# Second attention: first weight splits one batch earlier, first team's statistics two batches earlier

## The diff under test

Two constants and one table differ. ScalarE makes splits 0 and 1, with the wait for all weights in front of them, in batch 12 in place of 13, and VectorE their low parts in batch 13 in place of 14. Batch 13 has no high parts of its own, so batch 14 has no low parts. VectorE's statistics of the first team, and GpSimd's inverse root of them, move from batch 13 to batch 11. Normalising stays in batch 14.

```diff
-SPLIT_FROM, TEAM_STATS, TEAM_NORMAL = B - 3, B - 3, B - 2
+SPLIT_FROM, TEAM_STATS, TEAM_NORMAL = B - 4, B - 5, B - 2
...
-    SPLITS_OF = {B - 3: (0, 1), B - 2: (2, 3), B - 1: (4, 5, 6)}
+    SPLITS_OF = {B - 4: (0, 1), B - 3: (), B - 2: (2, 3), B - 1: (4, 5, 6)}
...
-            if n in (SPLIT_FROM + 1, SPLIT_FROM + 2):
+            if n > SPLIT_FROM:
                 for k in SPLITS_OF[n - 1]:
                     split_low(dve, k)
```

## The computation

```python
# second layer, attention (16 heads of 16)
scores = jnp.einsum('bhqd,bhkd->bhqk', Q, K) / scale
weights = jax.nn.softmax(scores, axis=-1)
attn = jnp.einsum('bhqk,bhkd->bhqd', weights, V)
...
x = x + attn @ Wo.T + bo
# second layer, feed-forward: 8 experts share wi and wo, each with a low-rank term
logits = jnp.einsum('bsd,ed->bse', _layernorm(x), gate_w) + gate_b
top_v, top_i = jax.lax.top_k(softmax(logits), 2)
inter = hidden @ wi.T + bi + (hidden @ lora_A[e].T) @ lora_B[e].T
out = out + gate[..., None] * (relu(inter) @ wo.T + bo)
```

## The kernel as it stood

| what | value |
|---|---|
| median of 3 runs | 767.71 us (766.89 to 768.02) |
| the profiled execution's own time | 767.59 us |
| its span in the profile | 765.7 us |
| TensorE matmuls busy | 715.2 us, 93% |
| VectorE busy | 500.9 us, 65% |
| ScalarE busy | 337.8 us, 44% |
| GpSimd busy | 294.9 us, 39% |
| mean granted TensorE clock | 0.98 of full speed |

### Its profile

How to read it: one execution, slowest core, us unless ns; L and a number is a source line. 1 busy time by engine, 2 the same in 40 slices (tenths; PEclk the granted TensorE clock), 3 DMA queues, 4 the chain that set the end, 5 groups by cost and what they waited for, 6 DMA issues and landing times. The chain is left out here.

```text
span 765.7 us, 16706 instructions
## 1 busy us (share of the span) xinstructions
PE 715.2 (93%) x6469; PEld 608.3 (79%) x6469; DVE 500.9 (65%) x1259; ACT 337.8 (44%) x691; POOL 294.9 (39%) x224
## 2 busy tenths in 40 slices
PE   4899999979989999999996999999998898999998
PEld 3678888855578898898885777777777787899998
DVE  4689888887762233310466787887887777767565
ACT  2112222137733212222556777787777642423323
POOL 2233333439831322331432876878768200000000
PEclk9999999999999999999998999999999999999999
DMA  9978000016967845452444697876871000000001
GB/s 299 333 226 51 25 25 25 26 36 193 220 149 133 207 135 153 165 170 48 110 105 81 127 160 160 168 149 146 157 143 28 2 2 13 1 25 1 25 6 32
DMA packets 65738, 81.54 MB, mean 106 GB/s; under 512 B 32034, under 2 KB 55170, under 8 KB 64466
## 3 DMA queue, kind: packets, MB, share of 16 engines
q1 hardware_dynamic: 62434, 72.22, 40.2%
q0 software_dynamic: 2816, 3.67, 2.6%
q10 hardware_dynamic: 416, 4.65, 1.6%
HBM read 60.45 MB, written 19.31 MB: 104 GB/s over the span
## 5 line engine op out<-in xcount | busy, mean ns | idle before, releaser
L1940 DVE TENSOR_REDUCE mx<-psum 112x2 f32<-112x750 f32 x128 | 113.3, 925 | 13.7 <-PE psum L2100 13.0
L1847 ACT ACTIVATE probs<-psum 125x448 f32<-125x448 f32 x192 | 91.1, 544 | 29.3 <-PE psum L2125 29.2
L854 PE MATMUL psum<-w_parts,c_parts 128*125 128x512 f32 x288 | 74.4, 412 | 11.0 <-DVE w_parts L623 10.5
L1754 POOL TENSOR_TENSOR half_sum<-probs 125x896 f32<-125x896 f32 x30 | 62.7, 2090 | 44.1 <-ACT probs L1847 44.1
L2125 PEld LDWEIGHTS psum<-qpk,kpk 128*125 128x125 bf16 x768 | 62.6, 142 | 18.6 <-issue 11.3
L2125 PE MATMUL psum<-qpk,kpk 128*125 128x112 bf16 x768 | 68.2, 228 | 6.3 <-ACT qpk L1828 4.2
L854 PEld LDWEIGHTS psum<-w_parts,c_parts 128*125 128x125 f32 x288 | 54.2, 191 | 25.1 <-DVE w_parts L623 10.5
L2100 PE MATMUL psum<-kpk,qpk 96*112 96x375 bf16 x256 | 63.1, 338 | 7.2 <-DVE mx L1940 5.7
L1760 POOL TENSOR_TENSOR tile_sum<-half_sum,probs 125x896 f32<-125x896 f32 x30 | 62.6, 2086 | 3.0 <-POOL half_sum L1754 0.7
L1186 PE MATMUL psum<-we,hT 128*112 128x256 f32 x256 | 61.0, 400 | 0.0
L1031 ACT ACTIVATE hT<-psum,b 128x224 f32<-128x224 f32 x64 | 25.2, 444 | 77.8 <-PE psum L1171 77.8
(11 more groups left out here) (234 smaller groups left out, 1502.4 us busy)
## 6 DMA issues: line engine op xcount, KB each, us to landing
we<-in_we SPq DMA_DIRECT2D x6, 2048.0 KB, 8.7
kparts_d<-kp SPq DMA_DIRECT2D x16, 562.5 KB, 5.5
kpk<-kparts_d SPq DMA_DIRECT2D x16, 562.5 KB, 6.2
ctx_all<-in_ctxT SPq DMA_DIRECT2D x16, 375.0 KB, 5.9
kpk<-kparts_d SPq DMA_DIRECT2D x16, 375.0 KB, 7.0
we<-in_we ACTq DMA_DIRECT2D x2, 2048.0 KB, 13.2
kpk<-kparts_d SPq DMA_DIRECT2D x16, 187.5 KB, 4.2
qparts_d<-qp SPq DMA_DIRECT2D x16, 168.0 KB, 3.4
```

Source lines behind the costliest of these rows:

```text
L854: ins = pe.matmul(banks[B_KV[t]][0:KT, :], parts_of[:, x, k, t * KT:(t + 1) * KT], w_parts[:, k, w], start=(k == 0 and (x, w) == SPLIT[0]) ...
L1754: pool.tensor_tensor(half_sum[:, m], probs[:, m, 0], probs[:, m, 1], ALU.add)\
L1847: act.activation(probs[:, m, t, g * HU * SQ:(g + 1) * HU * SQ], banks[B_ST[u % 3]][0:KT, 0:HU * SQ], ACT.Exp, scale=SCALE)\
L1940: dve.tensor_reduce(mx[:, n % 2, H + 2 * j:H + 2 * j + 2], psum[0:SQ, first:first + 2, 0:SK], AX.X, ALU.max)\
```

## On the chip

Run time went up by 0.91%.

The changed kernel took 773.99 us (median of 4 runs, 773.23 to 775.12), the kernel before 767.75 us beside it (4 runs). The ratio is 1.0091, 95% interval 1.0068 to 1.0114: slower, by 6.2 us.

What follows compares the result with a forecast made beforehand. TensorE was taken to be busy 11.36 of each 11.83 us batch only while ScalarE's exponentials free the score banks. 7.25 - 0.5 + 1.5 - 2.4 = +5.85 us on 767.7 gave 773.6 us, range 771.0 to 775.8.

Steps and rivals of the forecast that it cites:

- The direction: Whole kernel: slower by over 0.2%, chance 0.90; within 0.2% 0.03; faster by over 0.2% 0.07.
- the main cause: Batch 12: ScalarE, behind its third exponential, stands until the last weights, issued inside the same batch, land; +7.25 us.
- The wait's length: Batch 12: ScalarE stands from 561.1 us until the last weights land at 568.35 us, 7.25 us.
- the landing: Batch 12: the last weight transfer, issued at 561.45 us, takes 6.9 us to landing, at 568.35 us.
- The clock behind the stall: Batch 12: TensorE runs out of work for most of the stall and loses 1.5 us to a lower granted clock.
- made good: Batch 12: about 0.5 us of ScalarE's stall is made up afterwards, an estimate.
- Batch 13: Splits' 0.32 us leaves it while entering batch 12, nothing in all; low parts replace statistics of about the same length.
- Batch 14, the step that failed: Batch 14: low parts gone and GpSimd's root long done, so it falls from 14.57 to 12.15 us, -2.4 us.
- the clock's recovery with it: Batch 14: the -2.4 us includes recovery from a granted clock of 0.88, about 1.75 us lost over 14.57 us.

## Looking back

### Why the prediction came out as it did

The prediction was 773.6 us, 5.85 us above before; measured were 773.99 us and 6.24 us. The direction and the main cause held, but one term of the sum was not kept by the kernel, and that the size came out so close was partly luck.

**The main cause is ScalarE's wait for weights that are issued inside the same batch.** The kernel waits for all 13 weight transfers ahead of its first split. The change put this wait into batch 12, where the last transfer is issued at 561.07 us and lands 6.0 us later; ScalarE, which had ended its third exponential at 560.76 us and had the others behind the wait, stood for 6.34 us. Both directions were tried. With the last three transfers issued one batch sooner and the splits left where the change put them, batch 12 fell from 20.11 to 12.16 us, and the kernel took 768.34 us against 768.38 before. With the wait alone put into batch 12 of the kernel before, and nothing moved, batch 12 took 19.84 us, and the kernel 772.34 us against 765.15, a ratio of 1.0091, the same as that of the whole change.

**The wait's length.** Forecast 7.25 us, measured 6.34, and 6.70, 6.67 and 6.12 in other executions. It was mis-sized by the landing, 6.0 in place of 6.9 us; that the batch began 0.38 us sooner moved both ends of the wait. 28 KB took that long most likely because 562.5 and 375 KB of keys had been issued ahead of it, at 558.89 and 559.78 us: 56 KB of queries, issued before these keys at 554.89 us, landed in 3.7 us. The Trainium skill, "DMA: Bandwidth & Descriptors", section "Queues, rings and completion order", says that on each DMA engine descriptors are consumed in ring order; the trace agrees, as the small transfer landed at 567.1 us, behind keys that took 6.2 and 6.7 us to landing in the kernel before.

**The clock behind the stall.** The prediction put 1.5 us on the slower clock that follows on TensorE. TensorE stood for 7.25 us; its granted clock fell to 0.50, the lower of its two levels (1.2 of 2.4 GHz), at about 566.2 us, while it stood, and TensorE then worked at this level for 4.40 us, in which it did 2.2 us of full-speed work: 2.2 us lost. In the three other traces with this wait it worked at half clock for 3.6, 4.8 and 6.0 us, so this term alone goes from 1.8 to 3.0 us. Batch 12's excess of 8.28 us is 6.34 of wait, 0.32 of splits and 1.6 of the rest, so about 0.6 us was made good (the prediction took 0.5). With these three terms (the wait, the clock, what is made good) off by -0.9, +0.7 and -0.1 us, the batch came out 0.3 us under the 8.57 us that they make with the splits: errors of opposite sign, which is luck.

**Batch 13.** The prediction let the 0.32 us of the high parts leave this batch as they entered batch 12, and the low parts take the place of the first team's statistics. That held roughly: 12.15 became 11.74 us. The statistics' share is known by itself: with them put back into batch 13, behind the low parts, it took 12.89 us. In batch 11, where they went, they cost nothing that shows: 11.96 us, and 12.08 before.

**Batch 14, the step that failed.** The prediction took -2.4 us for it, "the clock's recovery with it", and let that reach the end. The batch did fall, by 2.67 us, from 14.57 to 11.90. But batch 15 rose by exactly as much, from 18.25 to 20.92 us. Two parts of this rise can be told apart, by the changed kernel with its last three weights issued one batch sooner, which has the changed kernel's order of work and in its profiled execution a full clock in these batches: its batch 15 took 18.62 us. So 18.62 - 18.25 = 0.37 us comes with the new order, and 20.92 - 18.62 = 2.30 us with the half clock. In batch 15 TensorE stood for 1.04 us (ScalarE's turned rows) and, from 607.94 us, for 1.03 us (its biased context). The granted clock fell between the two, at 607.2 us, and stayed at 0.50 until 614.0 us; the output product in it took 2.05 us in place of 1.13, and the bias product behind it 4.63 in place of 3.68:

```profile
605.07 0.95 PE L1588 MATMUL psum<-ctx_all 128*112 128x8 f32 x8 [1.04 <-ACT hnT L1436]
...
608.97 2.05 PE L2161 MATMUL psum<-wo,aT 128*112 128x128 f32 x8 [1.03 <-ACT aT L1837]
...
612.08 4.63 PE L2206 MATMUL psum<-ctx_all 128*112 128x256 f32 x16
```

In the kernel before, the same two pauses (1.04 and 1.27 us) passed at full clock, and it was batch 14, with pauses of 0.93 and 1.19 us, that ran at half clock for about 3.4 us, from 588.9 us on. The statistics moved alone made the same exchange, -1.91 us in batch 14 and +2.23 in batch 15. The place of the half clock followed the order of work: the three traces of kernels that leave the statistics and the splits where they were have it in batch 14, and of the five with either moved four have it in batch 15 and one, that with the weights issued sooner, in neither. No trace has it in both. Why the clock falls in one batch and not in the other was not settled. The Trainium skill, "TensorE: Matmul & The Clock Gate", section "What's actually happening", calls the throttled state the default, which activity releases; that fits the rows behind the long stall, where the clock fell while TensorE stood. Which short pauses will count no run here shows.

**What the small miss hides.** Without batch 14's gain the sum would have been 8.25 us, not 5.85. In the traces the whole comes to 7.5 us. The medians lie 6.24 us apart because the profiled execution of the changed kernel was the longest of its four, which spread over 1.9 us; in a second comparison, on another chip, they lay 6.75 us apart. So the gain of 2.4 us that the prediction counted did not last, and the spread of the runs covered most of the error. Two results bear this out: with the wait taken away and everything else kept, the kernel was no faster than before (768.34 us against 768.38, the 95% interval of the ratio begins at 0.9976, a gain of 1.8 us), and the changed kernel's median was only 0.4 us under that of the wait alone. A smaller gain in the executions that were not profiled is not ruled out.

### What to carry to other kernels

Before work with a wait in front of it goes earlier, find where the transfers that it waits for are issued: a semaphore that counts all weights is as late as the last of them, here 28 KB that the moved work didn't even use. Price such a wait at the time from its start to the last landing (6.1 to 6.7 us in these traces), plus the half clock that follows on TensorE (1.8 to 3.0 us here), less the little that is made good. And where a saving lies in a stretch at half clock, count only what remains if the half clock turns up in the next stretch.

### What the runs showed that was not expected

- **The half clock changes its place and its length.** Batch 14 with the same instructions took 14.57 us at a granted clock of 0.88 in one execution, 14.95 at 0.89 with the wait alone ahead of it, and 15.87 at 0.78 with three transfers sooner. A difference of about 1 us in one profiled stretch of this kernel can come from the clock alone; it takes the timed runs to tell, and they spread too: the kernel before took 765.41 to 773.61 us in 25 runs on one chip, with medians of 767.75, 768.38 and 765.15 us in the three comparisons.
- **A faster batch ran VectorE into GpSimd.** The low part of the weights at the start of batch 15 (two operands from SBUF) took 0.87 us before. After the change batch 14 ends sooner against GpSimd's sums, and it took 2.36 us, ending 0.55 us behind the GpSimd instruction under way:

```profile
600.75 2.36 DVE L1413 TENSOR_TENSOR wi_first<-ctx_all,wi_first 128x512 fp32r<-128x512 f32 x1
```

```profile
600.47 2.09 POOL L1760 TENSOR_TENSOR tile_sum<-half_sum,probs 125x896 f32<-125x896 f32 x1
```

  With the weights sooner it was 2.37 us (begun at 593.05, GpSimd's sum from 592.78 for 2.10 us), with the statistics alone moved 1.59 us (begun at 596.00, GpSimd's from 594.95 for 2.10 us): in all three VectorE ended 0.54 to 0.55 us behind GpSimd, and in the kernel before too (596.79 and 596.24 us), where its instruction had begun only 0.3 us ahead of GpSimd's end. The Trainium skill, "SBUF — State Buffer", section "Who interferes with whom", says that a VectorE instruction with two SBUF inputs contends with a GpSimd instruction that reads SBUF; the trace agrees. It cost little here: the reciprocal behind the low parts also needs TensorE's sums, which ended only at 603.20 us, so the low parts, done at 603.98 us, held it for 0.8 us at most, and at full clock batch 15 was 0.37 us longer than before.
